# Sixteen weight buffers, x loads on SyncE, earlier norm factors and an attention product in place

**Profiler page.** How to read it: one execution, slowest core, us unless ns; L and a number is a source line. 1 busy time by engine, 2 the same in 40 slices (tenths; PEclk the granted TensorE clock), 3 DMA queues, 4 the chain that set the end, 5 groups by cost and what they waited for, 6 DMA issues and landing times.

```text
span 1512.4 us, 19847 instructions; the slowest of 8 cores (1499.7 to 1512.4 us)
## 1 busy us (share of the span) xinstructions
PE 1330.4 (88%) x6148; PEld 575.0 (38%) x6148; DVE 1077.4 (71%) x1611; ACT 760.6 (50%) x1058; POOL 167.1 (11%) x292
## 2 busy tenths in 40 slices
PE   2798887879797799999989999899999999999974
PEld 1344443434343343433434343344334433434431
DVE  4864554586762888788787887878878788777871
ACT  2267776667743345434454344543455434554331
POOL 2122222122211000000000000000000000000000
PEclk9899998999999899999999999999999999999996
DMA  8788798587637346665456644664446644454323
GB/s 257 204 255 245 243 310 280 169 278 262 210 141 185 82 85 108 121 110 85 86 110 119 110 85 87 112 121 104 85 89 110 120 104 85 92 87 76 58 49 62
DMA packets 256855, 211.06 MB, mean 140 GB/s; under 512 B 212208, under 2 KB 220400, under 8 KB 256496
## 3 DMA queue, kind: packets, MB, share of 16 engines
q0 software_dynamic: 41024, 149.97, 35.9%
q1 hardware_dynamic: 215728, 59.84, 22.6%
HBM read 118.55 MB, written 41.94 MB: 106 GB/s over the span
## 4 chain that ended last, share of the span: by engine, by line
DVE 30%; DVEq 14%; ACT 12%; issue 8%; PE 4%; DMA 1%; ACTq 0%; POOL 0%; SPq 0%; POOLq 0%
DVE u L624 9%; DVE ta L626 9%; DVEq L609 9%; ACT u L685 7%; DVEq L140 3%; ACT h L670 3%; DVE u L141 2%; ACT u L678 2%; DVE tl L143 2%; PE p L733 2%; PE pp L720 2%; DVE ta L620 1%; DVE ta L622 1%; DMA qx2f<-qx 1%; DVE ta L606 0%
## 5 line engine op out<-in xcount | busy, mean ns | idle before, releaser
L733 PE MATMUL p<-w2t,qx2f 128*128 128x512 fp8e4 x2048 | 460.6, 387 | 68.7 <-DMA qx2f<-qx 68.4
L720 PE MATMUL pp<-w1t,xf 128*128 128x512 fp8e4 x2048 | 465.7, 381 | 0.0
L512 PE MATMUL pa<-xrf,wqt 128*128 128x512 bf16 x1536 | 354.3, 392 | 7.4 <-DVE wqt L327 3.4
L733 PEld LDWEIGHTS p<-w2t,qx2f 128*128 128x128 bf16 x2048 | 201.6, 99 | 327.0 <-issue 99.9
L670 ACT ACTIVATE h<-pp,st_d 128x1024 bf16<-128x1024 f32 x128 | 140.8, 1100 | 330.0 <-PE pp L720 329.9
L720 PEld LDWEIGHTS pp<-w1t,xf 128*128 128x128 bf16 x2048 | 190.2, 98 | 241.8 <-issue 31.2
L685 ACT ACTIVATE u<-u,cst,st_s 128x1024 f32<-128x1024 f32 x128 | 148.4, 1230 | 161.1 <-DVEq L632 161.1
L512 PEld LDWEIGHTS pa<-xrf,wqt 128*128 128x128 bf16 x1536 | 153.3, 101 | 195.4 <-issue 31.7
L364 DVE TENSOR_TENSOR_SCAN ks<-af,state,pa 128x512 f32<-128x512 f32 x64 | 81.8, 1278 | 101.5 <-ACT af L454 57.2
L624 DVE SCALAR_TENSOR_TENSOR u<-u,ta,bl 128x4096 f32<-128x4096 f32 x32 | 143.5, 4484 | 2.7 <-issue 0.4
L678 ACT ACTIVATE u<-h 128x1024 f32<-128x1024 bf16 x128 | 135.3, 1057 | 18.9 <-ACT h L670 0.9
(11 more groups left out here) (101 smaller groups left out, 908.4 us busy)
## 6 DMA issues: line engine op xcount, KB each, us to landing
xb<-x POOLq DMA_DIRECT2D x64, 512.0 KB, 5.5
wst<-w POOLq DMA_DIRECT2D x44, 512.0 KB, 8.0
u<-w POOLq DMA_DIRECT2D x42, 512.0 KB, 8.0
out<-xb POOLq DMA_DIRECT2D x32, 512.0 KB, 5.5
out<-outf POOLq DMA_DIRECT2D x32, 512.0 KB, 7.7
g<-w POOLq DMA_DIRECT2D x21, 512.0 KB, 8.1
bl<-w POOLq DMA_DIRECT2D x21, 512.0 KB, 7.9
at_scr<-atb SPq DMA_DIRECT2D x16, 512.0 KB, 6.6
```

What stands on the lines that cost most here:

```text
L512: mm = t.matmul(PS[3 * (s % 2) + q][:, :], WQT[:, 3 * j + q, c, :], XRF[:, i % 2, c, :], start=(c == 0), stop=(c == 7))
L720: mm = t.matmul(o[h], XF1[:, r, k, :], W1T[:, k, 1024 * c + 512 * h:1024 * c + 512 * (h + 1)], start=False, stop=(k == 7))
L733: mm = t.matmul(P2[:, 512 * h:512 * (h + 1)], QX2F[:, r, k, :], W2T[:, k, 512 * h:512 * (h + 1)], start=(k == 0), stop=(k == 31))
```

**Starting point.**

| | us |
|---|---|
| median of 3 runs | 1513.14 |
| lowest and highest run | 1511.49, 1548.22 |
| the profiled execution's own time | 1514.25 |
| its span on the slowest core | 1512.4 |
| spans of the cores | 1499.7 to 1512.4 |

**Task.**

```python
def layernorm_(x):            # no gain
    return (x - mean(x)) / sqrt(var(x) + 1e-5)
def weight_quant(w):          # ternary: needs the mean of |w| over the whole matrix first
    s = 1 / clip(mean(abs(w)), 1e-5)
    return clip(round(w * s), -1, 1) / s
def bitlinear(x, w, b):       # act_quant: rows of x scaled by their maximum to 127 and rounded
    return act_quant(x) @ weight_quant(w).T + b

xn = layernorm_(x)
q, kv, a = split(rmsnorm(xn, gamma) @ w_qkva.T)
kv_scan  = scan along the tokens of  s = sigmoid(a) * s + kv
attn = q * kv_scan
h = gelu(bitlinear(layernorm(xn, g1, b1_), w1, b1))
out = x + attn + bitlinear(layernorm(h, g2, b2_), w2, b2)
```

**Change tried.** The weight chunks go through 16 buffers: four of their own (two before), the two of `U1`, `G1`, `BL1`, and eight in the memory of `W2T`, which is declared as float32 and read as FP8. A list of jobs says which chunk is summed or rounded in which buffer and when. Sixteen chunks of `w1` and eight of `w2` stay in their buffers between the sum and the rounding; the other 40 are loaded twice as before. For that, the sum no longer writes over its buffer, but to `XF1`. SyncE issues the x loads of stage A, between the stores of the attention product; GpSimd issues the weights alone. Every third chunk of the projection's weights is scaled by ScalarE in eight pieces. From the second block on, the statistics are taken two tiles to a slot (0 and 1), and the factors follow in the slots 2 and 3. The product is written over the scan's tile, so the scan waits for the bias of two slots earlier, and the state is copied ahead of the product. In the first block the norms and transposes of the next block move one slot back.

```diff
@@
 NWQ = 24
-RING = 6
-FIRST_SLOT = 8
-ITEM_SLOTS = 50
-def item_slot(k):
-    return FIRST_SLOT + k * ITEM_SLOTS // 128
+NBUF = 16
+def job(j):            # kind, matrix, chunk, buffer, its load's number, order
+    if j < 32:
+        b = j % 16
+        return "sum", 0, j, b, (2 if b < 8 else 1) + j // 16 + 1, j
+    t = j - 32
+    if t < 64:
+        if t < 8:
+            r, a = t, None
+        elif t < 56:
+            r, a = (8 + (t - 8) // 2, None) if t % 2 else (None, (t - 8) // 2)
+        else:
+            r, a = None, 24 + t - 56
+        if r is None:
+            return "sum", 1, a, a % 8, 4 + a // 8 + 1, 32 + a
+        if r < 16:
+            return "round", 0, 16 + r, r, 4 if r < 8 else 3, r
+        return "round", 0, r - 16, 8 + r % 8, 3 + (r - 16) // 8 + 1, r
+    q = j - 96
+    if q < 8:
+        return "round", 1, 24 + q, q, 8, 32 + q
+    m = q - 8
+    return "round", 1, m, m if m < 8 else m % 4, 9 if m < 8 else 10 + (m - 8) // 4, 32 + q
+def job_slot(j):
+    if j < 32:
+        return 7 + j * 13 // 32
+    if j < 96:
+        return 22 + (j - 32) * 24 // 64
+    return 48 + (j - 96) * 12 // 32
+SUM_SLOT = (20, 46)
@@ memory
-        W2T = SB("w2t", [128, 32, D], FP8)
+        W2F = SB("w2f", [128, 8, D], F32)
+        W2T = W2F[:, :, :].bitcast(FP8).rearrange("p a (b e) -> p (a b) e", e=D)
-            AT32 = S("at32", [128, 2, 512], F32)
-            WST = S("wst", [128, 2, D], F32)
+            WST = S("wst", [128, 4, D], F32)
-            ring = [WST[:, 0, :], WST[:, 1, :], U1[:, 0, :], U1[:, 1, :], G1[:, :], BL1[:, :]]
+            buf = ([WST[:, b, :] for b in range(4)] + [U1[:, 0, :], U1[:, 1, :], G1[:, :], BL1[:, :]]
+                   + [W2F[:, b, :] for b in range(8)])
@@ GpSimd
-                for K in range(NITEM):
-                    if nextg < NG and K >= NWQ // 2 and (
-                            nextg == 1 or (K >= NWQ and item_slot(K - NWQ) >= 8 * (nextg - 2) + 6)):
-                        load_group(nextg)
-                        nextg += 1
...
-                    g.dma_start(ring[K % RING], item_src(K)).then_inc(s_wl[K % RING], 16)
+                g.wait_ge(s_xh[1], 16)
+                for c in range(NWQ):
+                    if c >= 16:
...
+                    load_w(wq_h, c, c % 16)
+                for c in range(32):
...
+                    load_w(w1_h, c, b)
+                def load_a(a):
+                    if a < 8:
+                        g.wait_ge(s_wsgn, a + 1)
+                    else:
+                        g.wait_ge(s_wabs, 32 + a - 8 + 1)
+                    load_w(w2_h, a, a % 8)
+                for a in range(8):
+                    load_a(a)
+                for i in range(16):
+                    load_a(8 + i)
+                    g.wait_ge(s_wsgn, 8 + i + 1)
+                    load_w(w1_h, i, 8 + i % 8)
+                for a in range(24, 32):
+                    load_a(a)
+                for m in range(24):
+                    if m < 12:
+                        g.wait_ge(s_wsgn, 32 + m + 1)
+                    else:
+                        g.wait_ge(s_wsgn, 32 + m + 4 + 1)
+                    load_w(w2_h, m, m if m < 8 else m % 4)
@@ SyncE
+                for m in range(4):
+                    load_x(m)
...
-                for f in range(2 * NG - 1):
-                    at_store(f)
+                load_group(1)
+                for i in range(NG - 1):
+                    at_store(2 * i)
+                    load_group(i + 2)       # waits for s_xr, tile by tile
+                    at_store(2 * i + 1)
+                at_store(2 * NG - 2)
@@ VectorE
+                    if s >= 2:
+                        v.wait_ge(s_atb, s - 1)
                     v.tensor_tensor_scan(KS[:, s % 2, :], AF[:, s % 2, :], PS[3 * (s % 2) + 1][:, :],
                                          STATE[:, j:j + 1], A.mult, A.add).then_inc(s_scan, 1)
                     v.drain()
+                    v.tensor_copy(STATE[:, j:j + 1], KS[:, s % 2, 511:512])
+                    v.drain()
                     v.wait_ge(s_mmq, s + 1)
-                    if s >= 2:
-                        v.wait_ge(s_atb, s - 1)
-                    v.tensor_tensor(AT32[:, s % 2, :], PS[3 * (s % 2) + 2][:, :], KS[:, s % 2, :],
+                    v.tensor_tensor(KS[:, s % 2, :], PS[3 * (s % 2) + 2][:, :], KS[:, s % 2, :],
                                     A.mult).then_inc(s_mul, 1)
-                    v.tensor_copy(STATE[:, j:j + 1], KS[:, s % 2, 511:512])
-                    if i == 0 and 3 * j + 8 < NWQ:
-                        for K in range(3 * j + 6, 3 * j + 9):
-                            wq_item(K)
-                    if i + 1 < NG:
-                        if j <= 3:
-                            stats_tile(4 * (i + 1) + j)
-                        if j == 3:
-                            stats_group(i + 1)
+                    if i == 0 and j <= 5:
+                        wq_item(3 * j + 6)
+                        wq_item(3 * j + 7)
...
+                    elif i + 1 < NG:
+                        if j <= 1:
+                            stats_tile(m0 + 2 * j)
+                            stats_tile(m0 + 2 * j + 1)
+                        if j == 2:
+                            stats_head(i + 1)
+                        if j == 3:
+                            stats_tail(i + 1)
@@ ScalarE
+                def wq_act(n):
+                    K = 3 * n + 2
...
+                    for c in range(8):
+                        a = sc.activation(WQT[:, K, c, :], buf[b][:, 128 * c:128 * (c + 1)], ACT.Copy,
+                                          scale=GAM[:, c:c + 1])
+                def sum_item(j):
...
+                    sc.activation(XF1[:, o % 2, 0:8, :], buf[b].rearrange("p (c e) -> p c e", c=8), ACT.Abs, accum_out=WS[:, o:o + 1]).then_inc(s_wabs, 1)
...
+                    late = 1 if i == 0 else 0
-                    if i + 1 < NG and (j == 5 or j == 6):
-                        xr_out(m0 + 2 * (j - 5))
+                    if i + 1 < NG and (j == 5 + late or j == 6 + late):
+                        xr_out(m0 + 2 * (j - 5 - late))
+                    if s <= 5:
+                        wq_act(s + 2)
```

More of the change, by code:

```diff
@@ L66, in build_program @@
         s_kload = SEM("s_kload")
+        s_xh = [SEM(f"s_xh{r}") for r in range(4)]
         s_xl = [SEM(f"s_xl{r}") for r in range(4)]
-        s_wl = [SEM(f"s_wl{r}") for r in range(RING)]
+        s_wl = [SEM(f"s_wl{b}") for b in range(NBUF)]
         s_g1l = SEM("s_g1l")
@@ L84, in build_program @@
         s_wqd = SEM("s_wqd")
+        s_wqa = SEM("s_wqa")
         s_wabs = SEM("s_wabs")
@@ L126, in build_program, with x_ready @@
         TL = SB("tl", [128, 4], F32)
-        def load_x(g, n, slot):
-            g.dma_start(XB[:, slot, :], rows(x_h, n % NTL)).then_inc(s_xl[slot], 16)
+        def x_ready(e, n):
+            if n < 4:
+                e.wait_ge(s_xh[n], 16 * 9)
+            else:
+                e.wait_ge(s_xl[n % 4], 16 * (n // 4))
         def ln1_scales(v, n):
             r = n % 2
-            v.wait_ge(s_xl[n % 4], 16 * (8 + n // 4 + 1))
+            x_ready(v, n)
             if n >= 2:
                 v.wait_ge(s_q1, n - 1)
+            else:
+                v.wait_ge(s_wsgn, 46)
             v.scalar_tensor_tensor(U1[:, r, :], XB[:, n % 4, :], ST_MU[:, n:n + 1], G1[:, :],
@@ L215, in _, with load_w @@
             @blkA.gpsimd
             def _(g):
[L217 to L225, removed]
-                for K in range(NITEM):
-                    if nextg < NG and K >= NWQ // 2 and (
-                            nextg == 1 or (K >= NWQ and item_slot(K - NWQ) >= 8 * (nextg - 2) + 6)):
-                        load_group(nextg)
-                        nextg += 1
[L231 to L236, removed]
-                        else:
-                            g.wait_ge(s_wsgn, P - NWQ - 64 + 1)
-                    g.dma_start(ring[K % RING], item_src(K)).then_inc(s_wl[K % RING], 16)
+                def load_w(h, c, b):
+                    g.dma_start(buf[b], h[c, :, :]).then_inc(s_wl[b], 16)
@@ new lines, in _ @@
+                g.wait_ge(s_xh[1], 16)
+                for c in range(NWQ):
+                    if c >= 16:
+                        p = c - 16
+                        if p % 3 == 2:
+                            g.wait_ge(s_wqa, p // 3 + 1)
+                        else:
+                            g.wait_ge(s_wqd, 2 * (p // 3) + p % 3 + 1)
+                    load_w(wq_h, c, c % 16)
+                for c in range(32):
+                    b = c % 16
+                    if c >= 16:
+                        g.wait_ge(s_wabs, c - 16 + 1)
+                    else:
+                        p = 16 + c if c < 8 else c
+                        if p % 3 == 2:
+                            g.wait_ge(s_wqa, p // 3 + 1)
+                        else:
+                            g.wait_ge(s_wqd, 2 * (p // 3) + p % 3 + 1)
+                    load_w(w1_h, c, b)
```

(113 more changed lines are left out.)

16 lines of the change are left out of this document (5 added, 11 removed).

**Forecast.** Attention took 464 us against a PE floor near 380, limited until 260 us by weight transfers; feed-forward's 1,049 us stay. Savings of 10, 1 each for two and about 5 each for five blocks make 37 us: 1,477 us, range 1,452 to 1,503.

**After the run.** Run time went down by 2.5%.

The changed kernel takes 1474.49 us (median of 4 runs, 1473.08 to 1474.94); the kernel before took 1512.59 us beside it. The ratio is 0.9745, with a 95% interval of 0.9733 to 0.9758: 38 us less. The profiled execution has a span of 1472.9 us on its slowest core, and 1465.1 to 1472.9 us over the cores.

The account below looks back on a forecast made before the run.

Parts of the forecast that it names:

- The diagnosis: Attention stage, block ends: GpSimd, issuing every load, sits 87.9 us waiting to reload x, with weight loads stuck behind.
- The remedy: Attention stage: 24 fewer weight loads, x loads out of the weights' queue, norm factors spread over earlier slots; 37 us together.
- The 24 saved loads: Attention stage: 24 of 152 weight loads go away, 12.6 MB, near 50 us of transfers at 250 GB/s.
- the weights' transfers limit that part: First stage until 260 us: DMA busy at 0.83 to 0.87, so weight transfers were taken as the limit.
- The norm factors: Attention stage, block ends: ScalarE waits 36.7 us for them; the change spreads them over the slots before their use.
- The sum by blocks: Attention stage: 10 us from the first block, 1 us each from the next two, about 5 each from the last five: 37.
- The 54 to 56 us: Attention stage before the change: time read for each block from 200 us on, at a clock of 0.91 to 0.93.
- The floor of 47 us: Attention blocks: ScalarE's work comes to about 45 us a block, so no block goes much below 47 us.
- The rival: Attention stage: x lands late, VectorE holds scans some 8 us in seven blocks, about 1,530 us; chance of slower 0.08.

**Why the prediction was right.**

The forecast was 1,477 us, and 1474.5 us were measured. The main cause of the 38 us is that TensorE, in the attention stage, stops less for work that VectorE brings late. On the slowest core of each kernel, from VectorE's first scan to its last, it waited 33.8 us for normalized x before and 10.8 us after, and 8.5 us and nothing for the sums behind the means of `w1` and `w2`; the granted clock there rose from 0.93 to 0.98. No single part of the change owns this gain. With the x loads back in GpSimd's queue and the norm factors late again, the rest of the change, mainly sixteen buffers and a new order of the weight chunks' sums and roundings, alone took 1484 us and made 28 of the 38 us. The two parts taken back there, put alone into the kernel before, brought its last scan forward by 20 to 31 us, on cores that kept their clock; the rest alone did so by 22 to 31 us.

- **The diagnosis** was that GpSimd, which issues every load, waits for free x tiles with the weights stuck behind. That held, but was half of it: before, VectorE stood 9.8 us in block 4 for a chunk that was issued only after four x loads, and that block (one of eight, 512 tokens each) went from 64.1 to 46.9 us. But TensorE's longest stop there, 7.8 us, was for the sum behind the mean of `w2`, which VectorE makes one slot before TensorE needs it. The change makes it two slots before, and the stop is gone in each of its variants. For the scan behind the late chunk TensorE stood only 2.7 us. The prediction does not name this stop.
- **The remedy** was sized wrongly in its parts. Moving the x loads to SyncE alone brings the last scan forward by 13 to 22 us in the kernel before (on cores that kept their clock), but only 3 us beside sixteen buffers: the two cure the same wait. Which gets the credit depends on what is done first; in this change the buffers and the order are enough.
- **The look-ahead** matters with the new order: with x loads on GpSimd, late factors, all loads made and only six loads ahead, the kernel took 1502 us, 18 us more than with sixteen buffers. About half of this lies in the first block (59.1 to 65.3 us), which the kernel before did faster (56.5 to 57.3 us), so the 18 us are not what the look-ahead gave to the change. VectorE's waits for weight chunks were 13.2 us at 1484 us, 45.0 us at 1502 us, and 29.1 us in the kernel before, which took 1512 us.
- **The 24 saved loads**, counted as near 50 us of transfers, give nothing. Loading them a second time left every block from 1 to 5 as it was, on cores that kept their clock, both with the x loads on SyncE and on GpSimd. The DMA was 0.83 to 0.87 busy before and 0.97 to 0.98 after in the same stretches, in a faster kernel; its share showed no limit. This is the step that failed: from a busy DMA the prediction went to "the weights' transfers limit that part".
- **The norm factors** a block ahead were given no term of their own; they are worth 7 us beside the buffers (1484 to 1477.5 us) and 8 to 12 us in the kernel before.
- **The sum by blocks** came out at 37 us, of 38.6 measured up to the last scan, by errors that cancelled: 10 us for block 0 (3.1 measured), 1 each for the next two (6.1 and 8.8), and 5 each for the last five (2.8, 17.2, 8.1, -5.3 and -1.7). That the total came so near is luck. The 54 to 56 us that it read for every block from 200 us on were means of stretches, and hid one block of 64.1 us among others of 50 to 55 us. The floor of 47 us that ScalarE was to set was too high: 44.7 us were reached in a block with 20 chunks for ScalarE, which was busy 38.8 us of it, and 43.8 us in one with 15.
- **What was missed** is also the end: sixteen of the last chunks share four buffers, VectorE waits 14.1 us there, and block 6 took 55.6 us after 50.3. No run tried another split of these buffers.
- **The rival** that x loads on their own queue would land late, beside up to sixteen weight loads in flight, did not happen: they landed in 7.4 us at the median (5.4 before, in the same stage), and VectorE's waits for x were 6.6 us in all (6.5 before).

Not settled is the split of the last 10 to 12 us, which are left when look-ahead, saved loads, x loads and factors are all taken back: new order of the jobs, product in place and ScalarE's share of the projection weights were not tried apart. Block 4 took 48.8 to 51.2 us there after 62.2 to 65.7. The traces point to the sum behind the mean of `w2`, which the new order makes two slots ahead of its use instead of one: TensorE's wait for it, 5.7 to 9.8 us on the eight cores before, is gone. A run with that sum alone moved was not made.

**What to carry to other kernels.**

An engine that issues loads in order is cured either by taking the waiting load out of its queue or by issuing the others early enough; here the first added 3 us to the second, where it was worth 13 to 22 us alone, so size them in combination. To see whether loads limit a stage, do not look at the share of the DMA or the idle time of the issuing engine: here the share rose from 0.87 to 0.97 from the kernel before to the changed one, and between two variants of it GpSimd's wait for x rose from 86.9 to 121.1 us while the time fell from 1502 to 1484 us. Follow the wait on to the engine that does most of the stage's work: a stop of 9.8 us of VectorE before a chunk cost TensorE 2.7 us, and a sum that VectorE made one slot before its use cost 7.8 us. And when buffers are reused for something else near the end of a stage, look there for the wait that comes back.

**What the runs showed of the hardware.**

A second issuing queue brought more than a shorter issue. The Trainium skill says (DMA: Bandwidth & Descriptors, section Issuing engines are not separate DMA queues) that transfers from all issuing engines share the same 16 DMA engines and interleave. The runs agree in that SyncE's loads were no faster: with sixteen buffers they landed in 7.4 us at the median, GpSimd's in 6.9 us, and the time changed by 3 us. But with six buffers the move brought the last scan forward by 13 to 22 us, where it took the waits of one stream out of the order of the other.

In the kernel before the cores fall into two groups, four of 1499.7 to 1502.2 us and four of 1510.8 to 1512.4 us, always one of each neighbouring pair (0 and 1, 2 and 3, and so on). The attention stage makes the difference: last scan at 442.9 to 446.5 or 453.6 to 455.4 us. With a look-ahead of six, all loads made, x loads on GpSimd and late factors put back into the changed kernel the groups are there again (1487.7 to 1493.3 and 1498.9 to 1500.6 us); with sixteen buffers they are gone (1465.1 to 1472.9 us). They are also gone with six buffers where SyncE issues the x loads (pairs that kept their clock: 1487.7 and 1485.6, 1484.1 and 1488.7 us), so more than the number of buffers decides it. Why one core of each pair is slower was not tried; the time of the slowest core gains about 10 us where the groups are gone.
